# Joint variance roots, residuals added in the matmul, and a shorter first maximum in a two-layer transformer kernel

### What does this kernel compute?

```python
x = x + xattn0(layernorm(x), ctx)      # stage a: 16 heads of 8, rotary positions
x = x + ffn0(layernorm(x))             # stage b: product-key experts, below
x = x + xattn1(layernorm(x), ctx)      # stage c: 16 heads, keys strided by 1, 2, 4, 8
x = x + ffn1(layernorm(x))             # stage d: rows scaled to int8 steps, one 128x128 product

def ffn0(x):                           # 8 heads, 2 x 32 keys, 16 of 1024 pairs per head
    inv = rsqrt(mean(x * x) + EPS); x_norm = x * inv * norm_w
    sim = einsum(x_norm @ wq, keys)    # per head: 32 similarities for each half
    s1, i1 = top_k(sim[0], 16); s2, i2 = top_k(sim[1], 16)
    scores, pk = top_k(s1[:, None] + s2[None, :], 16)
    hidden = gelu(x_norm . expert_down[idx]) * relu(scores)
    return sum(hidden * expert_up[idx])
```

### What does the change do?

- The variances of a, b, c and d go into one small array. One VectorE instruction adds the epsilons (`variances`), one GpSimd instruction takes all four roots (`roots`), and one VectorE instruction makes the three shifts (`shifts`). Four pieces `var_*`, three pieces `shift_*` and `root_d` are gone. A constant factor of b's norm moves into its weights.
- The residuals behind stages a and c are added by TensorE: a product with the identity (`residual_a`, `residual_c`) opens the accumulation, and ScalarE copies the sum out (`add_x1`, `add_x3`). ScalarE also centres the rows of d (`centred_d`).
- The first of the two maxima over candidates reads 38 columns per head in place of 94; eight of these are made by a new small VectorE instruction (`first_again`).
- `pair_sums_here` reads one operand from PSUM and writes a buffer of its own.
- GpSimd's candidates are split in three pieces, the PSUM banks are given to other tiles, and the lists of all engines are in a new order, with many pieces one or two steps later. On VectorE the pair of `variances` and `shifts` has `pairs_second` between them.

```diff
+NPAIR = sum(a * b for _, a, b in BLOCKS)
+NCAND = 2 * NKEY + NPAIR
 EPS = 1e-5
+
+EPS_B, FACTOR_B = EPS * EPS / (1.0 + EPS), (1.0 + EPS) ** -0.5
...
+    def together(t):
+
+
+        of = [i for i, r in enumerate((t + 1, t, t - 2, t - 4)) if 0 <= r < TILES]
+        return of[0], of[-1] + 1
...
-        b_cand = sb("b_cand", [P, EH, NCAND])
+        b_cand = sb("b_cand", [P, EH, NCAND + TOP // 2])
...
+        b_here = sb("b_here", [P, 2, max(len(HERE), 1), EXPERTS])
...
+            def residual_a(t, by=None):
+                pe.wait_ge(x_in[t % NX], 16 * (t // NX + 1))
+                freed(pe, by, ("a_ptcopy", GROUPS, 4, t))
+                pe.matmul(out_a_at, ident, a_x[:, t % NX, :], start=True, stop=False)
+
+            def output_a(t):
                 pe.wait_ge(S["a_ot_ready"], t + 1)
-                freed(pe, by, ("a_ptcopy", GROUPS, 4, t))
-                pe.matmul(out_a_at, a_ot[:, t % 2, :], wt[:, WO0, :], start=True, stop=True)\
+                pe.matmul(out_a_at, a_ot[:, t % 2, :], wt[:, WO0, :], start=False, stop=True)\
                     .then_inc(S["a_wo"], 1)
...
+            def residual_c(t, by=None):
+                pe.wait_ge(S["x2_ready"], t + 1)
+                freed(pe, by, ("b_here_ready", 1, 1, t + 3), ("b_xst_ready", 1, 1, t + 3), ("x1_ready", 1, 1, t + 3),
+                      ("a_ptcopy", GROUPS, 4, t + 3), ("a_exp", GROUPS, 3, t + 3), ("x3_ready", 1, 1, t - 1))
+                pe.matmul(out_c_at, ident, x2[:, t % NX2, :], start=True, stop=False)
+
+            def output_c(t):
                 pe.wait_ge(S["c_ot_ready"], t + 1)
-                freed(pe, by, ("a_ptcopy", GROUPS, 2, t + 4), ("c_ot_ready", 1, 1, t))
-                pe.matmul(out_c_at, c_ot[:, t % 2, :], wt[:, WO1, :], start=True, stop=False)
+                pe.matmul(out_c_at, c_ot[:, t % 2, :], wt[:, WO1, :], start=False, stop=False)
                 pe.matmul(out_c_at, ones[0:1, :], attn_bias[0:1, :], start=False, stop=True).then_inc(S["c_wo"], 1)
...
+            def add_x1(t):
+
+                act.wait_ge(S["a_wo"], t + 1)
+                wait(act, S["x2_ready"], t - NX1 + 1)
+                copy(x1[:, t % NX1, :], out_a_at).then_inc(S["x1_ready"], 1)
...
+            def add_x3(t):
+
+                act.wait_ge(S["c_wo"], t + 1)
+                wait(act, S["d_out_ready"], t - NX3 + 1)
+                copy(x3[:, t % NX3, :], out_c_at).then_inc(S["x3_ready"], 1)
+
+            def centred_d(t):
+
+                act.wait_ge(S["d_aggr"], t + 1)
+                wait(act, S["d_s1"], t - 1)
+                normalise(d_y[:, t % 2, :], x3[:, t % NX3, :], -1.0, mean_var[:, t % 2, 3, 0:1]).then_inc(S["d_y_ready"], 1)
...
             def roots(t):
-
-                of = [i for i, r in enumerate((t + 1, t, t - 2)) if 0 <= r < TILES]
-                if t + 1 < TILES:
-                    pool.wait_ge(S["a_var"], t + 2)
-                if 0 <= t < TILES:
-                    pool.wait_ge(S["b_var"], t + 1)
-                if t >= 2:
-                    pool.wait_ge(S["c_var"], t - 1)
-                lo, hi = of[0], of[-1] + 1
-                pool.tensor_tensor(abc_r[:, t % 2, lo:hi], abc_var[:, t % 2, lo:hi], neghalf[:, lo:hi], ALU.pow)\
-                    .then_inc(S["abc_rstd"], 1)
-
-            def root_d(t):
-                pool.wait_ge(S["d_var"], t + 1)
-                pool.tensor_tensor(d_r[:, t % 2, 1:2], d_r[:, t % 2, 0:1], neghalf[:, 0:1], ALU.pow)\
-                    .then_inc(S["d_rstd"], 1)
+                lo, hi = together(t)
+                pool.wait_ge(S["variances_ready"], t + 2)
+                wait(pool, S["a_xn_ready"], min(t, TILES))
+                wait(pool, S["b_xs_ready"], min(t - 1, TILES))
+                wait(pool, S["c_xn_ready"], min(t - 3, TILES))
+                wait(pool, S["d_s4"], t - 5)
+                pool.tensor_tensor(rstd[:, t % 2, lo:hi], variance[:, t % 2, lo:hi], neghalf[:, lo:hi], ALU.pow)\
+                    .then_inc(S["rstd_ready"], 1)
...
+            def pairs_of_largest(t):
                 pool.wait_ge(S["b_t1"], t + 1)
                 wait(pool, S["b_c2"], t)
-                sim = b_sim[:, t % 2, :, :].rearrange("p (h a) k -> p h a k", a=2)
                 top = b_top[:, :, :].rearrange("p (h a) k -> p h a k", a=2)
-                pool.tensor_tensor(b_cand[:, :, 0:NKEY], sim[:, :, 0, :], top[:, :, 1, 0:1].to_broadcast([P, EH, NKEY]),
-                                   ALU.add)
                 to0 = 2 * NKEY
                 for i, ni, nj in BLOCKS:
                     to = b_cand[:, :, to0:to0 + ni * nj].rearrange("p h (i j) -> p h i j", j=nj)
                     one = top[:, :, 0, i:i + ni].unsqueeze(3).to_broadcast([P, EH, ni, nj])
                     two = top[:, :, 1, 1:1 + nj].unsqueeze(2).to_broadcast([P, EH, ni, nj])
-                    pool.tensor_tensor(to, one, two, ALU.add)
+                    last = pool.tensor_tensor(to, one, two, ALU.add)
                     to0 += ni * nj
...
             for s in range(5, STEPS):
+                at(s - 4, pair_sums, 3)
+                if s - 3 < TILES + 4:
+                    roots(s - 3)
+                at(s - 4, pair_sums, 4)
+                at(s - 4, pair_sums, 6)
+                at(s - 2, rotated_a)
                 at(s - 4, pair_sums, 7)
-                at(s - 7, root_d)
+                at(s - 3, pairs_of_largest)
+                at(s - 3, pairs_of_first)
+                at(s - 3, pairs_of_second)
                 at(s - 3, pair_sums, 0)
-                at(s - 3, candidates)
                 at(s - 3, pair_sums, 1)
                 at(s - 3, pair_sums, 2)
-                at(s - 3, pair_sums, 3)
-                at(s - 3, pair_sums, 4)
-                if s - 2 < TILES + 2:
-                    roots(s - 2)
-                at(s - 1, rotated_a)
-                at(s - 3, pair_sums, 6)
...
-            def var_a(t):
-                dve.wait_ge(S["a_aggr"], t + 1)
-                dve.tensor_scalar(abc_var[:, (t - 1) % 2, 0:1], a_mv[:, t % 2, 1:2], EPS, None, ALU.add)\
-                    .then_inc(S["a_var"], 1)
-
-            def shift_a(t):
-                dve.wait_ge(S["abc_rstd"], t + 1)
-                dve.tensor_scalar(a_sh[:, t % 2:t % 2 + 1], a_mv[:, t % 2, 0:1], abc_r[:, (t - 1) % 2, 0:1], -1.0,
-                                  ALU.mult, ALU.mult).then_inc(S["a_shift"], 1)
+                wait(dve, S["shifts_ready"], t - 1)
+                dve.bn_aggr(mean_var[:, (t - 1) % 2, 0, :], a_st[:, t % 2, :]).then_inc(S["a_aggr"], 1)
+
+            def variances(t):
+                lo, hi = together(t)
+                if t < 0:
+                    dve.wait_ge(S["setup_pool"], 4)
+                for i, (signal, r) in enumerate((("a_aggr", t + 1), ("b_aggr", t), ("c_aggr", t - 2), ("d_aggr", t - 4))):
+                    if lo <= i < hi:
+                        dve.wait_ge(S[signal], r + 1)
+                dve.tensor_tensor(variance[:, t % 2, lo:hi], mean_var[:, t % 2, lo:hi, 1], epsilon[:, lo:hi], ALU.add)\
+                    .then_inc(S["variances_ready"], 1)
+
+            def shifts(t):
+                lo, hi = together(t)
+                hi = min(hi, 3)
+                if lo < hi:
+                    dve.wait_ge(S["rstd_ready"], t + 2)
+                    dve.scalar_tensor_tensor(shift[:, t % 2, lo:hi], mean_var[:, t % 2, lo:hi, 0], -1.0,
+                                             rstd[:, t % 2, lo:hi], ALU.mult, ALU.mult).then_inc(S["shifts_ready"], 1)
...
-            def add_x1(t):
-                dve.wait_ge(S["a_wo"], t + 1)
-                wait(dve, S["x2_ready"], t - NX1 + 1)
-                dve.tensor_tensor(x1[:, t % NX1, :], out_a_at, a_x[:, t % NX, :], ALU.add)\
-                    .then_inc(S["x1_ready"], 1)
...
+            def first_again(t):
+
+                dve.wait_ge(S["b_t1"], t + 1)
+                top = b_top[:, :, :].rearrange("p (h a) k -> p h a k", a=2)
+                dve.tensor_tensor(b_cand[:, :, NCAND:NCAND + TOP // 2], top[:, :, 0, :],
+                                  top[:, :, 1, 0:1].to_broadcast([P, EH, TOP // 2]), ALU.add).then_inc(S["b_again_ready"], 1)
+
             def pairs_first(t):
-                dve.wait_ge(S["b_cand_ready"], t + 1)
+                dve.wait_ge(S["b_pairs_ready"], 3 * t + 1)
+                dve.wait_ge(S["b_again_ready"], t + 1)
                 for h in range(EH):
-                    last = dve.max(b_ctop[:, h, 0:8], b_cand[:, h, :])
+                    last = dve.max(b_ctop[:, h, 0:8], b_cand[:, h, 2 * NKEY:NCAND + TOP // 2])
...
             def pair_sums_here(t, h):
+
                 dve.wait_ge(S["b_sim_ready"], t + 1)
-                place_of_weights(t, h)
+                sim = sim_at.rearrange("p (h k) -> p h k", k=NKEY)
                 dve.tensor_tensor(
-                    b_w[:, h % NW, :].rearrange("p (i j) -> p i j", j=NKEY),
-                    b_sim[:, t % 2, 2 * h, :].unsqueeze(2).to_broadcast([P, NKEY, NKEY]),
```

(228 more changed lines are left out.)

506 lines of the change are left out of this document (147 added, 359 removed).

### Where does the old version spend its time?

One profiled execution on the slowest core, in us unless ns is written; L12 is line 12 of the kernel. 1 busy time (PEld: TensorE's weight loads), 2 busy tenths in 40 slices (PEclk: granted clock), 3 DMA queues, 4 the chain that ended last, 5 costly groups with the idle time before them and its releaser, 6 DMA issues.

```text
span 1021.3 us, 24268 instructions
## 1 busy us (share of the span) xinstructions
PE 901.0 (88%) x7420; PEld 722.0 (71%) x7420; DVE 928.9 (91%) x3675; ACT 729.0 (71%) x2242; POOL 714.6 (70%) x499
## 2 busy tenths in 40 slices
PE   7777999999899999989999999899899988999886
PEld 6556777777777777777777777777777777777674
DVE  3698999999999999999999999999999999999973
ACT  2664777777777777777777777777777777777343
POOL 1467478787777887777778787777787777779530
PEclk8999899999999999999999999999999999999795
DMA  5000000000000000000000000000000000000000
GB/s 149 7 6 7 6 3 5 7 7 9 10 10 9 2 9 9 10 10 9 10 7 4 10 10 9 10 9 10 3 8 10 10 9 9 5 1 4 4 4 14
DMA packets 20400, 11.21 MB, mean 11 GB/s; under 512 B 3888, under 2 KB 20016, under 8 KB 20144
## 3 DMA queue, kind: packets, MB, share of 16 engines
q1 hardware_dynamic: 19024, 8.08, 2.9%
q10 hardware_dynamic: 1248, 1.57, 0.5%
HBM read 7.54 MB, written 2.10 MB: 9 GB/s over the span
## 4 chain that ended last, share of the span: by engine, by line
POOL 43%; DVE 40%; issue 8%; PE 6%; ACT 2%; DMA 0%; DVEq 0%; ACTq 0%; POOLq 0%
POOL b_sum L1042 25%; DVE b_w L1302 12%; DVE b_crest L1261 5%; POOL b_cand L1063 4%; DVE b_ctop L1267 4%; POOL b_cand L1053 4%; DVE b_ctop L1255 4%; DVE b_cg L1309 4%; POOL a_qkt L1032 3%; DVE b_w L1285 3%; POOL abc_r L1021 3%; POOL b_cand L1060 2%; DVE a_rope L1192 2%; POOL d_r L1026 1%; DVE a_nmax L1197 1%
## 5 line engine op out<-in xcount | busy, mean ns | idle before, releaser
L1042 POOL TENSOR_TENSOR b_sum<-b_sim 128x1024 f32<-128x1024 f32 x224 | 495.0, 2226 | 73.6 <-DVE b_w L1302 73.6
L1302 DVE SCALAR_TENSOR_TENSOR b_w<-b_sum,b_thr 128x1024 f32<-128x1024 f32 x224 | 301.2, 1346 | 0.0
L457 PE MATMUL H<-const,b_w 128*128 128x128 f32 x2048 | 275.9, 279 | 11.9 <-DVE b_w L1302 11.9
L457 PEld LDWEIGHTS H<-const,b_w 128*128 128x128 f32 x2048 | 234.3, 144 | 43.5 <-issue 22.9
L1032 POOL TENSOR_TENSOR a_qkt<-a_rope 128x256 f32<-128x256 f32 x32 | 51.6, 1613 | 158.6 <-DVE a_rope L1192 158.6
L869 ACT ACTIVATE c_p<-SC,c_nmax 128x128 f32<-128x128 f32 (+3 forms) x512 | 110.7, 352 | 14.1 <-DVE c_nmax L1340 14.1
L782 ACT ACTIVATE a_p<-SC,a_nmax 128x128 f32<-128x128 f32 x256 | 69.8, 384 | 36.7 <-DVE a_nmax L1197 36.7
L751 ACT ACT_TABLE_LOAD x64 | 82.1, 1283 | 1.1
L467 PE MATMUL PT<-up_sb,b_cg 128*128 128x128 f32 x512 | 66.7, 283 | 0.8 <-DVE b_cg L1309 0.8
L448 PE MATMUL H<-b_xst,down_t 128*128 128x128 f32 x512 | 67.4, 275 | 0.0
L467 PEld LDWEIGHTS PT<-up_sb,b_cg 128*128 128x128 f32 x512 | 62.7, 195 | 2.3 <-issue 1.1
(11 more groups left out here) (177 smaller groups left out, 2235.5 us busy)
## 6 DMA issues: line engine op xcount, KB each, us to landing
a_x<-in_x_dram SPq DMA_DIRECT2D x32, 64.0 KB, 2.0
out_dram<-d_out SPq DMA_DIRECT2D x32, 64.0 KB, 1.8
a_ctx<-in_ctx_dram SPq DMA_DIRECT2D x64, 8.0 KB, 1.6
raw<-in_L_ffn_wq_dram ACTq DMA_DIRECT2D x1, 1024.0 KB, 6.4
a_ctx<-in_ctx_dram SPq DMA_DIRECT2D x32, 32.0 KB, 1.9
a_ctx<-in_ctx_dram SPq DMA_DIRECT2D x32, 16.0 KB, 1.6
raw<-n_L_ffn_expert_down_dram SPq DMA_DIRECT2D x1, 512.0 KB, 5.2
up_sb<-in_L_ffn_expert_up_dram SPq DMA_DIRECT2D x1, 512.0 KB, 5.1
```

The source lines that it names most:

```text
L457: last = pe.matmul(H[:, c * P:(c + 1) * P], b_w[:, h % NW, c * P:(c + 1) * P], ident, start=(h == 0 and c % 4 == 0), stop=(h == EH - 1), i ...
L1042: pool.tensor_tensor(b_sum[:, (len(THERE) * t + k) % NS, :].rearrange("p (i j) -> p i j", j=NKEY), b_sim[:, t % 2, 2 * h, :].unsqueeze(2). ...
L1302: dve.scalar_tensor_tensor(b_w[:, h % NW, :], of, b_thr[:, t % 2, h:h + 1], of, ALU.is_ge, ALU.mult)\
```

### What were the times without the change?

| | |
|---|---|
| median of 3 runs | 1020.98 us (1019.07 to 1021.61) |
| the profiled execution's own time | 1023.08 us |
| its span | 1021.3 us |
| VectorE (DVE) busy | 928.9 us, 91% |
| TensorE matmul (PE) busy | 901.0 us, 88% |
| ScalarE (ACT) busy | 729.0 us, 71% |
| GpSimd (POOL) busy | 714.6 us, 70% |
| mean granted TensorE clock | 0.972 |

### What did the forecast say?

VectorE was taken to set the pace: its 29.29 us step less 2.2 us gives 27.1 us, equal to TensorE's, and mutual waits make it 27.6. Gaining 1.7 us on 32 tiles, 54 us, gave 967 us, range 945 to 995.

### Did it help?

Change in run time: +2.6%.

The changed kernel takes 1047.22 us (median of 4 runs, 1043.51 to 1050.11) against 1020.46 us before: a ratio of 1.0261, 95% interval 1.0225 to 1.0297. The forecast was 967 us.

What follows compares the result with a forecast made beforehand.

Steps and rivals of the forecast that it cites:

- a step 1.7 us shorter in all 32 tiles: Whole kernel: a step of 27.6 us instead of 29.29, a gain of 54 us over 32 tiles.
- half a microsecond of waits between the two: VectorE and TensorE, both full and in fixed order, wait on each other: from 27.1 to 27.6 us a step.
- The way to a slower kernel: New order leaves VectorE waiting over 2.2 us per step, for x1 or similarities: about 1030 us; slower by over 0.3%: 0.07.
- VectorE's own step: VectorE, steady part: 0.6 + 0.5 + 0.74 + 0.5 - 0.15 = 2.2 us less, a step of 27.1 us.
- The adds and the centring: VectorE loses the adds of x1 and x3 and the centring, three 128x128 pieces at 0.20 us: 0.6 us per tile.
- the wait for the shared root: VectorE's 0.74 us wait should vanish, as 1.3 us of maxima now stand between variances and shifts.
- eight maxima over 38 columns: VectorE's maxima should take some 0.85 us instead of 1.35 us over 94 columns: 0.5 us less.
- The identity products: TensorE: two products add about 0.4 us to 26.7 us a step, giving 27.1 us, the same as VectorE's new step.
- Filling and draining: Start and end of the kernel, outside the steady part: expected to stay about as long.

### Why was the prediction wrong?

The prediction was 967 us, a step 1.7 us shorter in all 32 tiles; the kernel takes 1047 us. The main cause is one that the prediction did not look at: the output buffer. SyncE's in-order list puts each store behind a context load, and that load waits for TensorE to turn the rows of stage a. The new order puts this turn one step later and leaves the use of the output buffer where it was, so in 22 tiles VectorE waits for a store of a tile that has been finished for two steps. With a third output buffer and nothing else changed, the kernel takes 980.98 us (0.956 of the kernel before, where the changed kernel takes 1.026); with two buffers and the store ahead of the loads in SyncE's list it takes 981.67 us.

The 22 steps with the wait take 676 us, 62 us more than 22 steps of 27.92 us. By an estimate from the trace, 34 us of that are the wait at its usual 1.8 us (29.48 us a step), about 9 us are waits that lasted longer, and about 17 us are the seven falls of the clock (2.4 us each, 31.90 against 29.48 us with waits of 1.8 us or less).

- **The time of a step was added up from VectorE's own work, TensorE's work and half a microsecond of waits between the two; the way back of the output buffer stood in it at nothing, without a reason.** This is the step that failed. In the profile before, nothing points there: the DMA share is about 3% and VectorE has no wait for a DMA in the steady part. That is bandwidth. What ran out was the order: the context load's issues and the store take 3.6 us together (513.23 to 516.83 us), and they start from a TensorE piece that the change had moved. The wait costs 1.56 us a step at the least (29.48 against 27.92 us). The Trainium skill, page "DMA: Bandwidth & Descriptors", section "Anatomy of one DMA — SWDGE (gpsimd) path", states that a wait for a semaphore takes place on the issuing sequencer before dispatch, and not on the DMA engines. The trace agrees: SyncE issues the context load only at 513.23 us, behind TensorE's turn, and the store behind it only at 515.04 us, though its data is there since 455.32.
- **The way to a slower kernel was seen as VectorE waiting for x1 or for the similarities, 1030 us.** The direction was right and the place wrong. Neither wait shows among VectorE's waits between 400 and 700 us; the store has 19.0 us there in 9 waits, and TensorE's scores behind the clock's falls have 8.0 us in 3. At its usual length the wait for the store takes just what the change had gained.
- **The sum held no term for TensorE's clock.** It was 1.00 in all steady steps before. The wait leaves TensorE 0.8 to 2.5 us idle before the values of stage a and up to 0.7 us before the residual of stage c, and behind seven of the 22 waits the granted clock then stood at 0.50 for about 7 us or more; the steps that hold these falls take 31.9 to 33.4 us. Filling the two gaps with 13 useless transposes took the falls from seven to one in the profiled runs and the kernel from 1.026 to 1.001 of the kernel before: about 2.5%, or 26 us, go with the gaps. That is between the medians; the two profiled runs, the fastest of the changed kernel (1043.51 us) and the slowest of the filled one (1032.34 us), lie 11 us apart. The remaining 4.5%, from 1.001 to 0.956, or 46 us, go when the wait goes. The Trainium skill, page "TensorE: Matmul & The Clock Gate", section "What's actually happening", says that the slow clock is the default and activity releases the fast one, at 1.2 and 2.4 GHz. The trace agrees on the levels: windows of 1 us inside a fall show 0.50 and those outside 1.00.
- **VectorE's own step was to fall by 2.2 us to 27.1 us, and with mutual waits to 27.6.** Right in its mechanism where it could act, and 0.3 us too short: 27.92 us in every step without the wait, 1.5 us less than the 29.4 us before. The adds and the centring are gone from VectorE, the wait for the shared root (0.74 us) is gone, and eight maxima over 38 columns take 0.80 us (start to start) in place of 1.27. Missed was that the 1024-wide masking of GpSimd's pair sums on VectorE got slower, 1398 ns on average in place of 1346, seven times a step, 0.3 to 0.4 us; it is 1393 ns in the kernel with the third buffer. Why was not tried.
- **The identity products were to bring TensorE to 27.1 us a step, as full as VectorE, and the two to wait on each other for half a microsecond.** The load came out so, 27.2 of 27.9 us in the kernel with the third buffer, but it was no limit: there VectorE waits for TensorE's product of stage d for under 0.2 us a step. With the products left out, and the late store kept, the steps without the wait took 27.9 to 28.0 us as before, and in the rest the clock fell more often (0.93 against 0.96), so that the kernel took 1.0317 of the kernel before.
- **Filling and draining were to stay about as long.** They did: with the third buffer 32 tiles at 1.5 us less would give 48 us, and the kernel gained 44.

### What carries over to other kernels?

When a pipeline's pieces are moved by a step, check every buffer's way back through all in-order lists, also those that the change does not touch: a store behind a load in one queue inherits the load's wait, and its data's age says nothing. Put stores ahead of loads that may wait, or give the output one buffer more; either turned 1.026 into about 0.956 here. A wait on the busiest engine can be paid twice if it opens gaps on TensorE, so look at the granted clock of a stretch before blaming TensorE's load.

### What did the runs show of the hardware?

- Short gaps on TensorE, in a step in which it is otherwise busy nearly all the time, were followed by about 7 us at clock 0.50 (3.4 us of full clock lost; once 5.1). Behind gaps of 1.8 to 2.5 us and then up to 0.7 us this happened five times in six; behind gaps of 0.75 to 1.1 us and then 0.7 us twice in sixteen. With two products a step left out, gaps ahead of the values of stage a of about the same 0.8 to 1.1 us were followed by a fall eleven times in eighteen, some of them half as long. So the length of the gap counts, by these rows, and does not decide alone; what else does was not tried.
- With the late store in place, transposes in TensorE's gaps made the kernel faster (1.0261 to 1.0009 of the kernel before), and leaving two products a step out did not help (1.0317, clock 0.93 in the stretch with the waits).
- GpSimd's 1024-wide pair sums took 2472 ns on average with the third buffer and 2226 ns before, with the same instruction. VectorE's waits in that kernel name none of them, and the cause stays open.
